# Zeroing the 128x6400 accumulator of a graph layer on ScalarE instead of GpSimd

**Profiler page.** The page is one execution under the profiler, slowest core; times in us unless marked ns, Lnnn a source line. Parts: engine busy times, 40 slices in busy tenths (PEclk is TensorE's granted clock), DMA queues, the critical chain, the costliest instruction groups (busy, mean ns, idle before and its releaser), DMA issues.

```text
span 947.9 us, 30622 instructions
## 1 busy us (share of the span) xinstructions
PE 834.5 (88%) x12742; PEld 716.1 (76%) x12742; DVE 778.0 (82%) x1151; ACT 131.2 (14%) x174; POOL 708.6 (75%) x718
## 2 busy tenths in 40 slices
PE   3789899989999999998899899899899999999894
PEld 2668777777777777787777778787777778777784
DVE  7888888888888888888788788888888888888766
ACT  2311111111111111111111111111111111111123
POOL 5777777777777777777777777777777777777774
PEclk9889999999999999999999999999999999999997
DMA  6322222222222222222222222222222222222212
GB/s 161 110 58 68 71 65 67 66 66 66 67 67 65 69 65 70 69 66 66 68 65 65 67 66 70 65 71 65 68 67 69 64 67 73 65 67 68 64 38 69
DMA packets 66416, 65.96 MB, mean 70 GB/s; under 512 B 29996, under 2 KB 54690, under 8 KB 66244
## 3 DMA queue, kind: packets, MB, share of 16 engines
q0 software_dynamic: 22112, 45.33, 18.3%
q1 hardware_dynamic: 43436, 17.90, 7.2%
q10 hardware_dynamic: 696, 0.26, 0.1%
HBM read 60.17 MB, written 3.27 MB: 67 GB/s over the span
## 4 chain that ended last, share of the span: by engine, by line
POOL 70%; issue 23%; DVE 3%; PE 2%; ACT 1%; DMA 1%; ACTq 0%; DVEq 0%; POOLq 0%
POOL ring L274 70%; DVE norm L374 1%; ACT ps L364 0%; PE ps L650 0%; DVE stats L380 0%; PE ps L762 0%; DMA x_sb<-x 0%; DVE t_rest L493 0%; PE ps L661 0%; PE ps L670 0%; POOL norm L189 0%; DMA ring<-proj,src_sb 0%; DVE t_low L496 0%; DVE mv L383 0%; DVE u_sb L602 0%
## 5 line engine op out<-in xcount | busy, mean ns | idle before, releaser
L274 POOL DMA_INDIRECT ring<-proj,src_sb x691 | 672.3, 973 | 210.5 <-issue 210.5
L650 PEld LDWEIGHTS ps<-p_parts,hot_t 128*128 128x128 bf16 x8625 | 493.6, 98 | 23.8 <-issue 0.9
L650 PE MATMUL ps<-p_parts,hot_t 128*128 128x128 bf16 x8625 | 502.8, 220 | 0.0
L661 PE MATMUL ps<-ring,ident 128*128 128x512 f32 x462 | 180.7, 514 | 78.7 <-DMA ring<-proj,src_sb 78.6
L490 DVE TENSOR_TENSOR t_sb<-ps,low_sb 128x896 f32<-128x896 f32 x116 | 125.8, 1084 | 143.4 <-ACT low_sb L343 98.1
L343 ACT ACTIVATE low_sb<-ps 128x896 f32<-128x896 f32 x116 | 105.8, 912 | 775.7 <-PE ps L661 775.7
L440 DVE TENSOR_TENSOR hot_t<-ps,node_of 128x3200 bf16<-128x3200 int16 x114 | 208.0, 1824 | 3.9
L661 PEld LDWEIGHTS ps<-ring,ident 128*128 128x128 f32 x462 | 78.8, 190 | 153.6 <-DMA ring<-proj,src_sb 93.5
L493 DVE TENSOR_TENSOR t_rest<-t_sb 128x896 f32<-128x896 f32 x116 | 126.7, 1092 | 0.1
L496 DVE TENSOR_TENSOR t_low<-t_rest 128x896 bf16<-128x896 f32 x116 | 126.0, 1086 | 0.1
L687 PE MATMUL ps<-hot,t_sb 128*128 128x64 bf16 x806 | 83.7, 194 | 1.7 <-DVE t_low L496 1.7
(11 more groups left out here) (57 smaller groups left out, 234.7 us busy)
## 6 DMA issues: line engine op xcount, KB each, us to landing
ring<-proj,src_sb POOLq DMA_INDIRECT x691
e_raw<-edge_rows SPq DMA_DIRECT2D x116, 63.0 KB
src_all<-src_narrow SPq DMA_DIRECT2D x115, 32.0 KB
proj<-p_sb SPq DMA_DIRECT2D x5, 320.0 KB, 2.5
out<-norm SPq DMA_DIRECT2D x6, 256.0 KB
x_sb<-x SPq DMA_DIRECT2D x4, 320.0 KB, 4.5
w_raw<-w1b_rows SPq DMA_DIRECT2D x1, 441.0 KB
src_sb<-src_cols SPq DMA_DIRECT2D x1, 413.0 KB, 8.5
```

The lines of the kernel that those rows point to most:

```text
L274: nc.gpsimd.indirect_dma_start(ring[:, s, t, :], None, proj, bass.IndirectOffsetOnAxis(ap=src_sb[:, g * TPG + t:g * TPG + t + 1], axis=0)) ...
L650: last = nc.tensor.matmul(z_ps[s][:, DMA_TILES * F:TPG * F], hot_t[:, g % HOTS, c, :], p_parts[:, c, part, :], start=False, stop=False)
L661: last = nc.tensor.matmul(z_ps[s][:, lo:hi], ident[:, :], rows[:, lo:hi], start=False, stop=True)
```

**Old kernel.**

- time, median of 3: 950.35 us (949.23 to 950.69)
- profiled execution, its own time: 949.67 us
- its span: 947.9 us
- mean granted TensorE clock: 0.986
- PE busy: 834.5 us (88%)
- DVE busy: 778.0 us (82%)
- POOL busy: 708.6 us (75%)
- ACT busy: 131.2 us (14%)
- chain that ended last: POOL 70%, issue 23%, DVE 3%, PE 2%, ACT 1%, DMA 1%

**Reference program.**

```python
h = jnp.maximum(_layernorm(x, axis=-1), 0.0)            # x: (3125, 128)
m = jnp.concatenate([h[src], edge_w], axis=1)           # one row for each edge
t = jax.nn.leaky_relu(m @ W1.T, negative_slope=0.01)
s = jax.ops.segment_sum(t, dst, num_segments=n_nodes)
deg = jax.ops.segment_sum(jnp.ones((dst.shape[0],)), dst, num_segments=n_nodes)
h_N = s / jnp.maximum(deg, 1.0)[:, None]
h_total = jnp.concatenate([h, h_N], axis=1)
out = x + jax.nn.relu(h_total @ W2.T + b2)
```

**Patch.** GpSimd no longer sets `sums` to zero. ScalarE does it, behind its five copies that make the second bf16 parts and ahead of the first group's `low`. VectorE waits for ScalarE's semaphore ahead of its first use of `sums` and for one fewer of GpSimd's constants.

```diff
-        early, consts = sem("early"), sem("consts")
+        early, consts, sums_zero = sem("early"), sem("consts"), sem("sums_zero")
...
             nc.gpsimd.memset(ones_b[:, :], 1.0).then_inc(consts, 1)
-            nc.gpsimd.memset(sums[:, :, :], 0.0).then_inc(consts, 1)
             for c in range(POOL_RESTS):
                 pool.wait_ge(turned, c + 1)
...
             for c in range(CHUNKS):
                 second_part(c)
+            nc.scalar.memzero(sums[:, :, :]).then_inc(sums_zero, 1)
             low(0, 0)
...
             dve.wait_ge(meta_in, 16)
-            dve.wait_ge(consts, 4)
+            dve.wait_ge(consts, 3)
+            dve.wait_ge(sums_zero, 1)
             dve.sem_inc(summed, SLOT_CREDIT)
```

**Outcome.** The kernel needs nearly the same time, 0.3% less.

| | before | after |
|---|---|---|
| time, median of 12 runs each | 950.24 us (947.07 to 951.61) | 948.24 us (944.65 to 949.64) |
| ratio to before | 1 | 0.997, 95% interval 0.9957 to 0.9982 |
| profiled execution, its own time | 949.67 us | 945.76 us |
| its span | 947.9 us | 943.9 us |
| VectorE's first five normalizations | 5.80 us | 1.37 us |

The kernel became faster by 0.18 to 0.43%, about 1.7 to 4.1 us. The profiled execution lies near the low end of its twelve, so its span (4.0 us shorter) is not taken for the size of the gain; the ratio of the twelve runs is, and the start of the gathers is read beside it.

What follows compares the result with a forecast made beforehand. The prediction took the prologue up to 33.8 us, then GpSimd's back-to-back gathers, as the bound: 4.4 us from VectorE's hold less 0.5 us for bunched stores is 3.9 us off 950.35, 946.4 us, range 945.1 to 948.5.

Steps and rivals of the forecast that it cites:

- VectorE is held until the memset's end: In the prologue, VectorE's first five normalizations wait for GpSimd's memset; without it 5.80 - 1.37 = 4.4 us go from the chain.
- ScalarE does the zeroing in its idle time at no cost: Before ScalarE's first 896-column activation: zeroing takes at most 6.6 us, fits the 12.66 us gap, adds nothing to the chain.
- all of the 4.4 us, less the stores, reaches the gathers: From VectorE's normalizations to the first gather: 4.4 us less about 0.5 us for stores arrives, 3.9 us.
- the stores of the projected rows are held back by SyncE's wait for the narrowed indices: On SyncE's queue in the prologue: first stores still go out near 23 us and bunch, costing perhaps 0.5 us.
- Sum: Whole kernel: 4.4 - 0.5 = 3.9 us off, first gather near 29.9 us, time about 946.4 us.
- whatever moves the first gather moves the end by as much: After the prologue: GpSimd's gathers run back to back nearly to the end, so the first gather's gain reaches the end whole.
- later groups keep the gain: In later groups: they should keep the 3.9 us, as TensorE and VectorE have idle time and move forward too.
- The rival: SyncE's blocked queue sets the first gather: stores land near 32.5 us, gain 1.3 us, time 949.0 us; within 0.2%: 0.11.

**Why the prediction was right, and where its sum missed.**

The main cause of the measured outcome: GpSimd's memset of 128x6400 ran from 7.32 to 12.74 us and held VectorE's first normalization until its end. With the memset gone the five normalizations took 1.37 us instead of 5.80, and the first gather, from which GpSimd's gathers run back to back nearly to the end (0.94 us each in the main, 0.30 us apart), came at 30.87 instead of 33.83 us. With only the memset put back, and the zeroing on ScalarE left in, they took 5.82 us, the first gather was at 33.82 us, and the ratio to the kernel before was 0.9991 (0.998 to 1.0003), against 0.997 (0.9957 to 0.9982) for the change, which is 2.9 us where 3.9 were predicted.

The hold itself is one instruction. For the normalizations by `x_sb`, this row of the kernel before gives durations in ns, least, median and most, the first and last start, and the shapes:

```profile
L374 DVE TENSOR_SCALAR norm<-x_sb,mv,rstd x25: 330/342/4968, 7.9 to 25.7; 128x128 f32<-128x128 f32 x25
```

and this one of the kernel after:

```profile
L374 DVE TENSOR_SCALAR norm<-x_sb,mv,rstd x25: 332/340/1472, 7.8 to 22.4; 128x128 f32<-128x128 f32 x25
```

4,968 ns against a median of 342, from 7.85 us on, ends at 12.82 us, 0.08 us behind the memset. The Trainium skill, SBUF — State Buffer, section "Who interferes with whom", has `tensor_scalar` among the VectorE instructions that can take the port pair it shares with GpSimd, and says: "Whoever issues first gets the shared pair for the whole instruction; the other **fully blocks** (not throttle)." The trace agrees: one normalization took the whole hold, 4.97 of the 5.80 us for five, where a slowdown would have spread over all of them. With only half of the memset put back beside ScalarE's zeroing (7.32 to 10.07 us) this row reads

```profile
L376 DVE TENSOR_SCALAR norm<-x_sb,mv,rstd x25: 328/335/2348, 7.8 to 23.0; 128x128 f32<-128x128 f32 x25
```

and the longest one again ends 0.1 us behind the memset. With the memset moved ahead of two index patterns of 2.9 us these held the normalizations instead (5.23 us for five, the last pattern over at 12.70 us, the longest single one 2,858 ns). In the changed kernel the statistics and aggregations that ran beside a pattern took 1.06 and 0.44 us for five, as without one.

Point by point:

- That VectorE is held until the memset's end, worth 5.80 - 1.37 = 4.4 us: right, 4.43 us.
- That ScalarE does the zeroing in its idle time at no cost, in at most 6.6 us: right. It took 5.54 us from 31.59 us on, with 6.89 us of idle time left. The same section has ScalarE wait for no other engine's port. The trace agrees as far as it goes: ScalarE's zeroing ran partly beside VectorE's making of the third bf16 parts, and VectorE's run of four took 3.02 us in both kernels.
- That all of the 4.4 us, less the stores, reaches the gathers: wrong. VectorE next narrows `last_i`, the loaded source indices of each group's last tile. In the kernel before nothing waited for that load, as VectorE came to it only at 13.57 us; now VectorE came to it at 9.18 us and waited 1.34 us, until it landed at 10.50 us. 4.43 - 1.34 = 3.09 us, and the second chunk's normalization came 3.04 us earlier. This term was left out of the sum: the trace of before shows no wait for that load.
- That the stores of the projected rows are held back by SyncE's wait for the narrowed indices, at a cost of 0.5 us: right in mechanism. Written 3.0 us earlier, the indices landed only 0.2 us earlier. The size was right for the changed kernel, where GpSimd stood 0.57 us between its last subtraction and the first gather, against 0.17 us before, 0.4 us more; the profile names no releaser for this gap, but with the first two stores issued ahead of the wait it was 0.17 us again. That the size came out right was in part luck, as the stores are a bound and not a fixed cost. With VectorE's 1.34 us wait taken out (the narrowing one chunk later) GpSimd waited 4.73 us for the stores, and the first gather came at 31.15 us. The stores were issued from 23.10 us on there, and from 22.79 us on in the changed kernel, so the estimate from this is that they would have held its first gather to about 30.8 us even without VectorE's wait: the predicted 29.9 us were not to be had with that queue.
- Sum: 3.04 us from VectorE, 0.33 us more by the last chunk (fewer collisions with GpSimd's subtractions: 3.04 instead of 3.36 us for the fourth chunk's normalizations), 0.4 us lost to the stores, 2.96 us at the first gather. At the fourth gather it was 38.87 - 35.51 = 3.36 us, as the first one took 1.36 us instead of 1.75. The predicted 3.9 us was about 0.9 us too much; the ratio of 0.997 on 950.35 us is 2.9 us, with 1.7 to 4.1 us in the interval, and the median of 948.24 us lies 1.8 us above the predicted 946.4 and only 0.26 us inside its range of 945.1 to 948.5.
- That whatever moves the first gather moves the end by as much: not so in general, and that it came near here was luck. It did for the changed kernel because its next two gathers took 1.22 and 1.15 us, as in the kernel before. With half of the memset put back the first gather came 3.37 us ahead of the kernel before, but the second took 3.69 us. With the memset ahead of the patterns the first gather came 1.57 us ahead, the second took 3.68 us, and nothing was gained. The fourth gather goes better with the time than the first:

| kernel | first gather, us | fourth gather, us | ratio to before |
|---|---|---|---|
| before | 33.83 | 38.87 | 1 |
| changed | 30.87 | 35.51 | 0.997 |
| changed, memset put back | 33.82 | 38.85 | 0.9991 |
| changed, half of the memset put back | 30.46 | 37.35 | one run only, 950.4 us |
| changed, memset ahead of the patterns | 32.26 | 39.40 | 0.9995 |
| changed, narrowing later | 31.15 | 36.90 | 0.997 |
| changed, two stores ahead | 30.55 | 35.59 | 0.9974 |
| changed, both of these | 29.11 | 33.56 | 0.9933 |

- That later groups keep the gain: borne out by the times of the changed kernel, 2.9 us of its 3.36 at the fourth gather, within the interval. The last gather started at 910.74 instead of 915.51 us, but single executions scatter too much there to size it: with the memset put back the first gather was at 33.82 us, as in the kernel before, and the last one 1.33 us earlier all the same (914.18 us).
- The rival, that the stores alone would hold the first gather at 32.5 us and the time at 949.0 us, did not come true: they had landed by 30.87 us. The median of 948.24 us lies nearer to its 949.0 than to the forecast, but its gain of 1.3 us lies outside the measured 1.7 to 4.1, and the forecast's 3.9 inside.

This row of the 40 slices from 9 to 32 us of the kernel after shows the held-back stores, first the tenths in which the DMA engines were busy, then GB/s:

```profile
DMA  4456999998765222222100000269999999981120
GB/s 89 137 198 254 316 299 193 277 262 199 167 198 177 93 100 95 83 92 78 47 25 13 0 0 19 58 174 281 325 328 323 320 311 318 306 231 37 44 58 2
```

From about 20.5 to 24 us nearly nothing moved, though ScalarE had written two chunks of rows (copies at 16.11 and 18.31 us); from about 24.5 us on all five stores went out in one burst near 320 GB/s. With the first two stores issued ahead of the wait the first gather came only 0.32 us earlier, at 30.55 us, since the path over VectorE and GpSimd's subtractions ended at 30.4 us. With both bounds moved, the narrowing one chunk later as well, it came at 29.11 us, ratio 0.9933 (0.9908 to 0.9957). So what the hold's removal did not deliver sat behind two bounds of nearly the same height.

**What to carry to other kernels.**

Before a gain of x on one engine is passed on to the end, ask of each load that this engine reads next, and of each queue that its results feed, when it would be ready if the engine came x earlier; a wait that shows nowhere in the trace of before may start right behind the work that is taken away. That GpSimd is idle afterwards does not make a long GpSimd instruction in a prologue free: look for the one VectorE instruction whose longest time is far above its median and ends with it. Moving the work to another engine helps if it frees that moment; the one other place on GpSimd that was tried, ahead of the patterns, only changed which instruction did the holding. And read a gain some instructions behind the first one that it moves: here a second gather of 3.7 us took back what the first had won.

**What the runs showed of the hardware that was not expected.**

GpSimd's first gathers, beside VectorE's run of four tensor-tensor instructions of 128x640, took 1.2 to 3.7 us, against 0.94 us for most of the later ones. In the changed kernel the second one ran beside that run (31.37 to 34.39 us) and took 1.22 us. With half of the memset it took 3.69 us and ended at 35.81 us, 0.84 us behind the run (31.96 to 34.97 us); with the memset first, 3.68 us, 0.83 us behind the run. With the narrowing later it was the first gather, 2.94 us, 1.05 us behind the run. It looks as if a gather can be held until VectorE's run is over, but why it is in some executions and not in others was not isolated. The row for it in the kernel with half of the memset, VectorE in the timeline:

```profile
31.96 3.01 DVE L429 TENSOR_TENSOR p_parts<-norm,p_parts 128x640 bf16<-128x640 f32 x4
```
